# New instruction orders on four engines of a fused decoder layer, and 50 fewer filler matmuls on TensorE

## The chip, the cores and the metric

The kernel runs on one core of one Trainium2 chip. The metric is the time of one execution on the device in microseconds. The kernel before took 176.56 us, the median of three runs from 176.40 to 177.32 us.

## The reference

One decoder layer works on `x` of 4 rows by 256 positions by 128 features. It has three parts, and each ends in a residual sum and a layer norm.

```
# 1: gated linear recurrence with ternary weights and 8-bit activations ("bitlinear")
x = rmsnorm(hidden_states, attn_norm_w)
i = bitlinear(x, w_i)
f = jax.nn.sigmoid(bitlinear(x, w_f))
f = lower_bound + (1.0 - lower_bound) * f
i = swish(i) * (1.0 - f)
o = hgrn_scan(i, f)                       # h = f_t * h + i_t over the positions
o = rmsnorm(o, g_norm_w) * swish(bitlinear(x, w_g))
residual = bitlinear(o, w_o) + residual
y = bitlinear(rmsnorm(residual, mlp_norm_w), w_gate)
gate, y = jnp.split(y, 2, axis=-1)
return residual + bitlinear(swish(gate) * y, w_down)
# 2: attention over ctx_1024 (keys and values alike), with a padding mask, then @ W.T + b
# 3: mixture of 8 experts of 128 -> 512 -> 128, top 2 by a router, every expert computed for every position
h = jax.nn.gelu(jnp.einsum('td,edh->eth', xf, W1) + b1[:, None, :], approximate=False)
expert_out = jnp.einsum('eth,ehd->etd', h, W2) + b2[:, None, :]
out = jnp.einsum('etd,te->td', expert_out, weights)
```

`bitlinear` divides each position by the root of its mean square, scales it by its largest magnitude, rounds it to 8 bits, multiplies by a weight rounded to -1, 0 or 1, and scales back.

## The kernel before

The 4 rows are split into two units of two rows, that is four tiles of 128 positions each. Each unit goes through the steps of part 1 by itself. From the down projection on, the work goes in three late pieces: row 0, row 1, and rows 2 and 3 together. The experts are 17 items: expert 0 for row 0, expert 0 for row 1, experts 1 to 7 for unit 0, and experts 0 to 7 for unit 1.

Each engine has its own queue and takes its instructions strictly in the order in which the program lists them. That order is written by hand in a table, `ORDER`, with one string for each of the engines PE, ACT, DVE and Pool. A word such as `in_q:0` names a step and its unit. The same word can stand in the strings of several engines, and each engine then does its own part of that step. Semaphores hold an engine where it needs another's result. So the table decides only what stands behind a waiting instruction.

The words that matter here are these.

- `in_u`, `in_var`, `in_q`, `in_deq`: the first norm. `in_u` multiplies by the norm weight (`u`) and sums squares on ACT, `in_var` makes the variance on DVE (L1032 to L1048) and its root on Pool (L646), `in_q` quantises (L1056 to L1070) and transposes (L1436), and `in_deq` spreads the scale over the columns on PE (L1462) and copies it on ACT (L783).
- `means`, `mean_w`, `round`, `turn_w`: the ternary weights. `means` is a sum of magnitudes on DVE (L941, L944, L946) and a sum over partitions on PE, `mean_w` makes scales (L952 to L967), `round` rounds on ACT (L728) and clips on DVE (L974), and `turn_w` transposes on PE and moves the result on ACT. Part 0 is `w_i` and `w_f`, part 1 is `w_g` and `w_o`, part 2 is `w_gate` and `w_down`.
- `if`, `sigmoids`, `g`, `swish`, `scan`, `gain`, `o`, `out_var`, `out_q`, `res`: the recurrence and its output. `mlp_q`, `gate0` to `gate3`, `zsq`, `z_var`, `z_inv`, `quant_z`, `z_q`, `down`: the gated product and its projection. `x1`, `scores`, `softmax`, `turn`, `attend`, `ln2`, `x2`: the attention.
- `gram`, `sum_w`, `total_w`, `root_w`, `scale_w`: norms of the expert weights. `whigh:m:n` (ACT, L756) and `wlow:m:n` (DVE, L1018) split the n-th pair of experts of weight m (0 is `W1`, 1 is `W2`) into a high and a low half in fp16.
- `fc1:n:c` and `fc2:n:j`: the products of item n on PE (L1641 to L1646, and L1670 to L1674). `gelu:n:c` is L883 on ACT. `high` and `low` split the activations from item 5 on. `combine:n` adds an item's result on DVE.
- `warm:n`: n matmuls of zeros (`idle`) into a bank that nothing reads, L1625. They only keep TensorE at work.

The loads are issued by the SP and ACT queues and are the same in both kernels.

Of the kernel before, what the change touches and what calls it, by code (L numbers as in the profile page):

```python
# [152 lines left out]
def made_by(where, n, c):  # L153
# [15 lines left out]
        fc1:0:2 res:1 fc1:0:3 fc1:1:0 router:0 fc1:1:1 fc2:0:0 fc1:1:2 fc1:1:3 fc2:0:1 fc1:2:0 fc2:1:0 fc1:2:1
        turn_gates:0 fc1:2:2 fc1:2:3 bias2:0 fc2:1:1 fc1:3:0 fc1:3:1 fc2:2:0 fc2:2:1 mlp_q:1 fc2:2:2 gate0:1 gate1:1  # L170
        fc1:3:2 fc1:3:3 fc2:2:3 gate2:1 fc1:4:0 fc1:4:1 gate3:1 fc2:3:0 fc2:3:1 fc1:4:2 fc1:4:3 fc2:3:2 fc2:3:3
        fc2:4:0 z_q0:1 z_q1:1 z_q2:1 z_q3:1 fc1:5:0 fc1:5:1 down:2 fc1:5:2 fc2:4:1 fc1:5:3 fc1:6:0 fc2:4:2 fc2:4:3
        fc1:6:1 x1:2 fc1:6:2 fc1:6:3 scores:2 fc1:7:0 fc1:7:1 turn:2 fc2:5:0 attend:2 fc2:5:1 fc1:7:2 fc1:7:3
        fc2:5:2 fc1:8:0 fc2:5:3 fc1:8:1 fc1:8:2 x2:2 fc1:8:3 fc2:6:0 fc2:6:1 fc2:6:2 fc1:9:0 fc1:9:1 fc2:6:3 fc1:9:2
        fc1:9:3 fc2:7:0 fc2:7:1 fc1:10:0 router:1 fc2:7:2 fc1:10:1 fc1:10:2 fc2:7:3 fc1:10:3 fc1:11:0 fc2:8:0
        fc2:8:1 fc2:8:2 fc1:11:1 fc1:11:2 fc2:8:3 fc1:11:3 fc1:12:0 fc2:9:0 fc2:9:1 turn_gates:1 fc2:9:2 fc1:12:1
        fc2:9:3 fc1:12:2 fc1:12:3 bias2:1 fc2:10:0 fc1:13:0 fc2:10:1 fc1:13:1 fc2:10:2 fc2:10:3 fc1:13:2 fc1:13:3
        fc2:11:0 fc1:14:0 fc2:11:1 fc2:11:2 fc2:11:3 fc1:14:1 fc1:14:2 fc2:12:0 fc2:12:1 fc1:14:3 fc2:12:2 fc2:12:3
# [3 lines left out]
        in_u:0 round:0 turn_w:0 round:1 in_u:1 round:2 in_q:0 in_deq:0 turn_w:1 sigmoids:0 g:0 in_deq:1 in_q:1 o:0
        out_var:0 ctx:0 ctx:1 turn_w:2 out_q:0 turn_small g:1 res:0 mlp_var:0 sigmoids:1 mlp_q:0 gate0:0 gate1:0
        gate2:0 gate3:0 zsq0:0 zsq1:0 zsq2:0 zsq3:0 whigh:0:0 whigh:1:0 quant_z:0 z_q0:0 z_q1:0 z_q2:0 z_q3:0 o:1
        whigh:0:1 out_var:1 x1:0 softmax:0 x1:1 turn:0 whigh:1:1 softmax:1 turn:1 whigh:0:2 gelu_table out_q:1 x2:0
        x2_t:0 gelu:0:0 gelu:0:1 x2:1 gelu:0:2 x2_t:1 gelu:0:3 gelu:1:0 gelu:1:1 res:1 gelu:1:2 router:0 gelu:1:3
        mlp_var:1 gelu:2:0 gelu:2:1 turn_gates:0 gelu:2:2 gelu:2:3 whigh:1:2 whigh:1:3 whigh:0:3 gelu:3:0 gelu:3:1
# [1538 lines left out]
```

## Time and profile before

| what | value |
|---|---|
| median of three runs | 176.56 us |
| the profiled execution's own time | 177.44 us |
| its span, first to last instruction | 175.6 us |
| PE busy | 160.7 us, 92% |
| ACT busy | 134.1 us, 76% |
| DVE busy | 132.9 us, 76% |
| Pool busy | 71.1 us, 40% |
| fillers on PE (L1625) | 140, busy 28.2 us |
| granted clock of TensorE over the span | 0.996 |

The profiled execution is 1.84 us longer than its span, and 0.88 us longer than the median of the three runs. All times below that come from the trace count from the start of the span. A busy PE isn't PE at its peak, as matmuls are pipelined and their ends are modelled. The fillers are counted as busy too.

### The profile page before, as it was taken

How to read it: one execution, taken by the hardware profiler on the slowest of the kernel's cores; microseconds unless marked ns; L12 is line 12 of the kernel's file. 1: busy time of each engine (PE TensorE's matmuls, PEld its weight loads, DVE VectorE, ACT ScalarE, POOL GpSimd, SP SyncE). 2: the span in 40 equal slices, each digit the busy share in tenths (PEclk: the TensorE clock that was granted, in tenths of full speed). 3: DMA queues.
4: the chain of work that ended last, by engine and by line, in shares of the span. 5: the costliest groups of instructions: out<-in, count | busy, mean ns of one | idle time of the engine just before them, and what ended most of it. 6: DMA issues, size and time to landing. Idle time of an engine off the chain costs nothing.

```text
span 175.6 us, 4030 instructions
## 1 busy us (share of the span) xinstructions
PE 160.7 (92%) x1425; PEld 116.3 (66%) x1425; DVE 132.9 (76%) x433; ACT 134.1 (76%) x319; POOL 71.1 (40%) x76
## 2 busy tenths in 40 slices
...
DMA packets 11141, 7.17 MB, mean 41 GB/s; under 512 B 906, under 2 KB 10098, under 8 KB 11122
## 3 DMA queue, kind: packets, MB, share of 16 engines
...
q10 hardware_dynamic: 960, 0.46, 1.0%
...
HBM read 6.40 MB, written 0.52 MB: 39 GB/s over the span
## 4 chain that ended last, share of the span: by engine, by line
PE 68%; DVE 16%; ACT 8%; issue 3%; DMA 3%; POOLq 0%; POOL 0%; DVEq 0%; ACTq 0%
PE Y L1670 8%; PE H L1641 8%; PE H L1646 8%; PE H L1642 8%; PE Y L1672 6%; PE Y L1674 6%; PE Y L1673 6%; ACT junk L763 3%; DMA xt<-in_x 3%; PE Y L1625 2%; PE B L1436 1%; PE A L1551 1%; DVE q_d L1070 1%; PE A L1593 1%; PE A L1538 1%
## 5 line engine op out<-in xcount | busy, mean ns | idle before, releaser
L883 ACT ACTIVATE hid<-H,b_T,w_in_scale 128x512 f32<-128x512 f32 (+1 forms) x64 | 46.9, 759 | 11.3 <-PE H L1646 9.1
L697 POOL TENSOR_TENSOR wide<-hid,h_hi 128x512 f16<-128x512 f32 x35 | 41.6, 1212 | 20.6 <-ACT h_hi L891 13.1
L1672 PE MATMUL Y<-w_hi,h_hi 128*128 128x128 f16 x176 | 30.8, 219 | 0.0
L1673 PE MATMUL Y<-w_lo,h_hi 128*128 128x128 f16 x176 | 30.8, 219 | 0.0
L1674 PE MATMUL Y<-w_hi,wide 128*128 128x128 f16 x176 | 30.8, 219 | 0.0
L1625 PE MATMUL Y<-idle 128*128 128x384 bf16 x140 | 28.2, 342 | 0.0
L1641 PE MATMUL H<-x_hi,w_hi 128*128 128x512 f16 (+1 forms) x64 | 23.9, 373 | 0.1
L1646 PE MATMUL H<-x_lo,w_hi 128*128 128x512 f16 (+1 forms) x64 | 23.8, 372 | 0.0
L1642 PE MATMUL H<-x_hi,w_lo 128*128 128x512 f16 (+1 forms) x64 | 23.8, 372 | 0.0
L1306 DVE TENSOR_TENSOR wide<-hid,h_hi 128x512 f16<-128x512 f32 x13 | 11.2, 865 | 13.0 <-ACT h_hi L891 13.0
L891 ACT ACTIVATE h_hi<-hid 128x512 f16<-128x512 f32 x32 | 18.6, 621 | 2.2 <-PE Y L1674 2.1
L1625 PEld LDWEIGHTS Y<-idle 128*128 128x128 bf16 x140 | 14.4, 106 | 8.8 <-issue 2.4
L1672 PEld LDWEIGHTS Y<-w_hi,h_hi 128*128 128x128 f16 x176 | 17.3, 98 | 2.7
L1673 PEld LDWEIGHTS Y<-w_lo,h_hi 128*128 128x128 f16 x176 | 17.2, 98 | 2.5
L1674 PEld LDWEIGHTS Y<-w_hi,wide 128*128 128x128 f16 x176 | 17.2, 98 | 0.0
L1670 PEld LDWEIGHTS Y<-w_sb,hid 128*128 128x128 f32 x128 | 15.6, 192 | 1.1 <-ACT hid L883 0.2
L1670 PE MATMUL Y<-w_sb,hid 128*128 128x128 f32 x128 | 16.2, 276 | 0.0
L1324 DVE SCALAR_TENSOR_TENSOR acc<-Y,gate_s,acc 128x128 f32<-128x128 f32 x44 | 12.3, 342 | 2.4 <-PE Y L1674 1.8
L1646 PEld LDWEIGHTS H<-x_lo,w_hi 128*128 128x128 f16 x64 | 6.3, 98 | 7.1
L650 POOL TENSOR_TENSOR rstd<-lnv,minus_half 128x2 f32<-128x2 f32 (+1 forms) x6 | 4.9, 818 | 14.6 <-DVE lnv L1088 14.6
L1018 DVE SCALAR_TENSOR_TENSOR w_lo<-w_sb,w_up,w_hi 128x1024 f16<-128x1024 f32 x8 | 10.0, 1281 | 0.0
L1641 PEld LDWEIGHTS H<-x_hi,w_hi 128*128 128x128 f16 x64 | 6.3, 99 | 4.1 <-ACT hid L883 1.2
...
## 6 DMA issues: line engine op xcount, KB each, us to landing
...
```

The lines of the kernel that those rows point to most:

```text
L697: v.tensor_tensor(h_lo[:, n % 2, c, 0:cols], hid[:, n % 2, c, 0:cols], h_hi[:, n % 2, c, 0:cols], ALU.subtract).then_inc(h_lo_pool, 1)
L883: a.activation(hid[:, n % 2, c, 0:cols], fc1_bank(n, c)[:, 0:cols], ACT.Gelu, scale=w_in_scale[:, g, 0, l:l + 1], bias=b1_T[:, e * CHUNKS ...
L891: a.activation(h_hi[:, n % 2, c, 0:cols], hid[:, n % 2, c, 0:cols], ACT.Copy).then_inc(h_hi_act, 1)
L1324: v.scalar_tensor_tensor(acc[:, t, :], bank, gate[:, t, e:e + 1], acc[:, t, :], ALU.mult, ALU.add).then_inc(combined, 1)
L1625: t_.matmul(warm, idle[:, 0:P], idle[:, 0:3 * P], start=True, stop=True)
L1641: t_.matmul(bank, w_hi[0][:, e, cols], x_hi, start=True, stop=False)
L1642: t_.matmul(bank, w_lo[0][:, e, cols], x_hi, start=False, stop=False)
L1646: t_.matmul(bank, w_hi[0][:, e, cols], x_lo, start=False, stop=True).then_inc(fc1_done, 1)
L1670: last = t_.matmul(bank, hid[:, n % 2, c, cols], w_sb[1][:, e, rows], start=(c == 0), stop=(c == CHUNKS - 1))
L1672: t_.matmul(bank, h_hi[:, n % 2, c, cols], w_hi[1][:, e, rows], start=(c == 0), stop=False)
L1673: t_.matmul(bank, h_hi[:, n % 2, c, cols], w_lo[1][:, e, rows], start=False, stop=False)
L1674: last = t_.matmul(bank, h_lo[:, n % 2, c, cols], w_hi[1][:, e, rows], start=False, stop=(c == CHUNKS - 1))
```

## The change

Only the table `ORDER` changes. Every step is still there once on each engine, in another order, and the numbers behind `warm` are smaller: 140 fillers become 90. Ahead of `if:0` there are 45 before and 15 after, and ahead of `out_q:0` 75 and 39. From the diff, the first line of PE's string:

```diff
-        warm:13 means:0 warm:9 turn_w:0 means:1 warm:17 means:2 warm:5 in_q:0 in_deq:0 turn_w:1 warm:1 if:0 warm:7
+        warm:9 means:0 warm:3 turn_w:0 means:1 warm:1 means:2 warm:1 in_q:0 in_deq:0 warm:1 if:0 turn_w:1 warm:9 g:0
```

TensorE from its first instruction to the second unit's turn, before. `idle` marks a filler, `wabs` the weights' means, `wraw` the rounded weights, `q_d` the quantised activations and `ctx` the attention's keys.

```order
L1625 MATMUL Y<-idle 128x384 x13
L1398 MATMUL Y<-wabs,ones 128x2
L1625 MATMUL Y<-idle 128x384 x9
L1408 MATMUL H<-ident,wraw 128x128 x2
L1398 MATMUL Y<-wabs,ones 128x2
L1625 MATMUL Y<-idle 128x384 x17
L1398 MATMUL Y<-wabs,ones 128x2
L1625 MATMUL Y<-idle 128x384 x5
L1436 MATMUL A<-ident,q_d 128x128 x4
L1462 MATMUL B<-ident,deq_in 128x128 x4
L1408 MATMUL H<-ident,wraw 128x128 x2
```

The same place after:

```order
L1625 MATMUL Y<-idle 128x384 x9
L1398 MATMUL Y<-wabs,ones 128x2
L1625 MATMUL Y<-idle 128x384 x3
L1408 MATMUL H<-ident,wraw 128x128 x2
L1398 MATMUL Y<-wabs,ones 128x2
L1625 MATMUL Y<-idle 128x384
L1398 MATMUL Y<-wabs,ones 128x2
L1625 MATMUL Y<-idle 128x384
L1436 MATMUL A<-ident,q_d 128x128 x4
L1462 MATMUL B<-ident,deq_in 128x128 x4
L1625 MATMUL Y<-idle 128x384
```

The 44 fillers ahead of the first transpose of `q_d` have become 14. The second transpose of weights now stands behind the products of `if:0`, and nine fillers follow it, ahead of `g:0`.

VectorE (DVE) in the first norm, before. The rows begin behind the scales of `w_i` and `w_f`.

```order
L974 TENSOR_SCALAR wraw<-wraw 128x128 x2
L1032 TENSOR_SCALAR peakq_in<-peak_in 128x4
L1041 TENSOR_SCALAR tail_in<-ssx_in 128x4
L1048 SCALAR_TENSOR_TENSOR var_in<-ssu_in,tail_in 128x4
L952 TENSOR_SCALAR wmean<-Y 128x2
L957 RECIPROCAL wscale<-wmean 128x2
L944 TENSOR_REDUCE wabs<-wraw 128x1
L946 TENSOR_REDUCE wabs<-wraw 128x1
L954 TENSOR_SCALAR wmean<-Y 128x1
L955 TENSOR_SCALAR wmean<-Y 128x1
L957 RECIPROCAL wscale<-wmean 128x2
L1056 SCALAR_TENSOR_TENSOR step_in<-root_in,peakq_in 128x4
```

The same place after:

```order
L1032 TENSOR_SCALAR peakq_in<-peak_in 128x4
L1041 TENSOR_SCALAR tail_in<-ssx_in 128x4
L1048 SCALAR_TENSOR_TENSOR var_in<-ssu_in,tail_in 128x4
L974 TENSOR_SCALAR wraw<-wraw 128x128 x2
L941 TENSOR_REDUCE wabs<-wraw 128x2
L944 TENSOR_REDUCE wabs<-wraw 128x1
L946 TENSOR_REDUCE wabs<-wraw 128x1
L952 TENSOR_SCALAR wmean<-Y 128x2
L957 RECIPROCAL wscale<-wmean 128x2
L1056 SCALAR_TENSOR_TENSOR step_in<-root_in,peakq_in 128x4
```

The variance has gone ahead of the clip, and the scales of the last two weights (L954, L955), which wait for PE's sum, have gone behind the quantising. On Pool, `in_var:0` has gone ahead of `in_u:1`.

ScalarE (ACT) where the attention ends and the experts begin, before. `qT_d` is the second unit's `out_q:1`, `x_hi` the high half of the experts' input, `w_hi` a high half of expert weights and `hid` a GELU.

```order
L756 ACTIVATE w_hi<-w_sb,w_up 128x1024
L898 ACT_TABLE_LOAD
L898 ACTIVATE gelu_idle<-ones 128x1
L768 ACTIVATE qT_d<-B 128x512
L868 ACTIVATE x_hi<-H 128x256
L871 ACTIVATE x_T<-H 128x256
L883 ACTIVATE hid<-A,b_T,w_in_scale 128x256
L883 ACTIVATE hid<-H,b_T,w_in_scale 128x256
L868 ACTIVATE x_hi<-H 128x256
```

The same place after:

```order
L756 ACTIVATE w_hi<-w_sb,w_up 128x1024
L898 ACT_TABLE_LOAD
L898 ACTIVATE gelu_idle<-ones 128x1
L868 ACTIVATE x_hi<-H 128x256
L871 ACTIVATE x_T<-H 128x256
L883 ACTIVATE hid<-A,b_T,w_in_scale 128x256
L756 ACTIVATE w_hi<-w_sb,w_up 128x1024
L883 ACTIVATE hid<-H,b_T,w_in_scale 128x256
L868 ACTIVATE x_hi<-H 128x256
```

`out_q:1` has left this place, and goes behind the first GELU of item 1. A high half of weights now stands between the first GELU and the second.

Three moves on DVE bear on the middle as well. `mlp_q:0` stood behind `gram:0 vw:0`, and now stands behind `vw:0 vw:1 gram:0`. `scale_w:0` has left the run of `gate`s and `zsq`s of unit 0. `wlow:0:2 wlow:0:3` now stand among the `gate`s of unit 1 and `wlow:1:0` ahead of its `quant_z`; none stood there before.

## Rows read from the trace of the kernel before

**Rows 1.** The page's chain that ended last, by engine.

```profile
PE 68%; DVE 16%; ACT 8%; issue 3%; DMA 3%; POOLq 0%; POOL 0%; DVEq 0%; ACTq 0%
```

**Rows 2.** Busy time by stage: stretch and length, then busy us (instructions), clock, DMA.

```profile
64.90:167.35 102.45, 101.58 (x987) 77.02 (x988) 74.83 (x218) 85.78 (x160) 50.10 (x43) 1.00 0.02 4
```

**Rows 3.** PE in order of time: start us, us, line, tiles, count.

```profile
3.39 4.04 PE L1625 MATMUL Y<-idle 128*128 128x384 bf16 x13
...
7.40 1.62 PE L1625 MATMUL Y<-idle 128*128 128x384 bf16 x9
...
15.86 1.06 PE L1462 MATMUL B<-ident,deq_in 128*128 128x128 f32 x8
...
23.14 0.93 PE L1488 MATMUL A<-ident,deq_bc 128*128 128x128 f32 x4 [0.31 <-DVE deq_bc L1144]
```

**Rows 4.** DVE in order of time, from the first means to the first scan.

```profile
7.60 0.41 DVE L941 TENSOR_REDUCE wabs<-wraw 128x2 f32<-128x256 f32 x1
...
8.93 1.65 DVE L974 TENSOR_SCALAR wraw<-wraw 128x128 f32<-128x128 f32 x2
...
10.85 0.16 DVE L1048 SCALAR_TENSOR_TENSOR var_in<-ssu_in,tail_in 128x4 f32<-128x4 f32 x1
...
11.41 0.93 DVE L944 TENSOR_REDUCE wabs<-wraw 128x1 f32<-128x768 f32 x1
12.26 0.51 DVE L946 TENSOR_REDUCE wabs<-wraw 128x1 f32<-128x352 f32 x1
...
14.77 0.87 DVE L1070 TENSOR_SCALAR q_d<-u,inv_in 128x128 f32<-128x128 f32 x4
...
22.30 1.27 DVE L1144 TENSOR_TENSOR_SCAN deq_bc<-wide 128x256 f32<-128x256 f32 x2
```

**Rows 5.** Pool in order of time, in the first norm.

```profile
9.24 1.26 POOL L657 TENSOR_TENSOR u<-xt,norm_w 128x512 f32<-128x512 f32 x1
11.09 1.04 POOL L646 TENSOR_TENSOR root_in<-var_in,half 128x4 f32<-128x4 f32 x1 [0.59 <-DVE var_in L1048]
```

**Rows 6.** The page's loads: size, median us from issue to landing.

```profile
wraw<-in_L_attn_w_gate SPq DMA_DIRECT2D x1, 32.0 KB, 5.7
```

**Rows 7.** ACT in order of time, first rounding of part 2 and first tanh.

```profile
14.65 1.59 ACT L728 ACTIVATE wraw<-wraw,round_up,wscale 128x768 f32<-128x768 f32 x2
...
18.91 0.72 ACT L786 ACTIVATE wide<-wide,half_mean 128x512 f32<-128x512 f32 x1 [1.08 <-DVE wide L1121]
```

**Rows 8.** DVE in order of time, unit 0's MLP and the end of attention.

```profile
37.32 0.50 DVE L1056 SCALAR_TENSOR_TENSOR step_mlp<-root_mlp,peakq_mlp 128x4 f32<-128x4 f32 x1
...
43.85 0.17 DVE L994 TENSOR_SCALAR w_power<-w_norm 128x4 int32<-128x4 int32 x1
...
44.34 0.94 DVE L1209 TENSOR_REDUCE peak_z<-wide 128x1 f32<-128x352 f32 x2
...
61.76 0.87 DVE L1070 TENSOR_SCALAR q_d<-u,ginv 128x128 f32<-128x128 f32 x4
```

**Rows 9.** ACT in order of time, ahead of the experts.

```profile
61.34 1.14 ACT L756 ACTIVATE w_hi<-w_sb,w_up 128x1024 f16<-128x1024 f32 x1
...
63.90 0.58 ACT L768 ACTIVATE qT_d<-B 128x512 bf16<-128x512 f32 x1
64.38 0.38 ACT L868 ACTIVATE x_hi<-H 128x256 f16<-128x256 f32 x1
```

**Rows 10.** PE, transposes of `mlp_q:1` (order of time), and `z_q0:1` (the chain).

```profile
80.92 0.60 PE L1436 MATMUL B<-ident,q_d 128*128 128x128 f32 x4
...
92.85 0.33 PE A L1524 x3
```

**Rows 11.** DVE in order of time, unit 1's gated product to its quantising.

```profile
83.25 0.52 DVE L1199 SCALAR_TENSOR_TENSOR wide<-wide,A 128x352 f32<-128x352 f32 x1 [0.46 <-ACT wide L826]
...
91.85 0.72 DVE L1219 TENSOR_SCALAR wide<-wide,inv_z 128x352 f32<-128x352 f32 x2
...
92.62 3.67 DVE L1018 SCALAR_TENSOR_TENSOR w_lo<-w_sb,w_up,w_hi 128x1024 f16<-128x1024 f32 x3
```

More of the change, by code:

```diff
@@ L169 @@
[L169 to L178, printed above, removed]
@@ L179 @@
-        fc1:15:0 fc2:13:0 fc2:13:1 fc2:13:2 fc1:15:1 fc1:15:2 fc2:13:3 fc1:15:3 fc1:16:0 fc2:14:0 fc2:14:1 fc1:16:1
+        warm:9 means:0 warm:3 turn_w:0 means:1 warm:1 means:2 warm:1 in_q:0 in_deq:0 warm:1 if:0 turn_w:1 warm:9 g:0
+        in_q:1 in_deq:1 ctx:0 o:0 if:1 ctx:1 turn_w:2 warm:1 g:1 warm:14 out_q:0 turn_small warm:1 res:0 vw:0 vw:1
+        gram:0 warm:12 sum_w:0 warm:1 mlp_q:0 warm:1 gate0:0 gate1:0 warm:2 gate2:0 gate3:0 gram:1 o:1 warm:11
+        z_q0:0 z_q1:0 z_q2:0 z_q3:0 down:0 warm:1 down:1 warm:11 x1:0 warm:1 scores:0 sum_w:1 warm:3 x1:1 turn:0
@@ new lines @@
+        scores:1 attend:0 warm:1 turn:1 warm:1 attend:1 warm:1 x2:0 warm:2 fc1:0:0 fc1:0:1 fc1:0:2 x2:1 warm:2
+        fc1:0:3 out_q:1 fc1:1:0 router:0 fc1:1:1 fc2:0:0 res:1 fc1:1:2 fc1:1:3 fc2:0:1 fc1:2:0 fc1:2:1 fc2:1:0
+        fc2:1:1 turn_gates:0 fc1:2:2 fc1:2:3 bias2:0 fc1:3:0 fc1:3:1 mlp_q:1 fc1:3:2 gate0:1 gate1:1 fc2:2:0 fc2:2:1
+        fc1:3:3 gate2:1 fc2:2:2 fc2:2:3 gate3:1 fc1:4:0 fc2:3:0 fc1:4:1 fc2:3:1 fc1:4:2 fc2:3:2 fc1:4:3 fc1:5:0
+        fc2:3:3 fc1:5:1 z_q0:1 z_q1:1 z_q2:1 z_q3:1 fc2:4:0 down:2 fc2:4:1 fc1:5:2 fc1:5:3 fc2:4:2 fc2:4:3 fc1:6:0
@@ L180 @@
+        fc1:13:2 fc1:13:3 fc2:11:2 fc2:11:3 fc1:14:0 fc2:12:0 fc1:14:1 fc1:14:2 fc2:12:1 fc2:12:2 fc2:12:3 fc1:14:3
+        fc1:15:0 fc2:13:0 fc2:13:1 fc1:15:1 fc1:15:2 fc2:13:2 fc2:13:3 fc1:15:3 fc1:16:0 fc2:14:0 fc2:14:1 fc1:16:1
         fc2:14:2 fc2:14:3 fc1:16:2 fc1:16:3 fc2:15:0 fc2:15:1 fc2:15:2 fc2:15:3 fc2:16:0 fc2:16:1 fc2:16:2 fc2:16:3""",
     "ACT": """
[L182 to L183 removed]
@@ L184 @@
[L184 to L187, printed above, removed]
-        mlp_q:1 gate0:1 gelu:3:2 gate1:1 gelu:3:3 gate2:1 gelu:4:0 gate3:1 gelu:4:1 zsq0:1 zsq1:1 zsq2:1 zsq3:1
```

64 lines of the change are left out of this document (36 added, 28 removed).

## The prediction

> **What bounds the kernel now.** I read the chain of waits first. It runs mostly over PE (68%), with DVE at 16% and ACT at 8% [rows 1]. PE's share alone doesn't tell what a new order is worth, since 140 of its matmuls are fillers, so I split the span by stage. From the first product of the experts, at 64.90 us, to the last one, PE is busy for 101.58 of 102.45 us [rows 2]. That stage is as long as PE's work, and an order can only shift it or tear holes in it. Behind it stands a tail of 8.2 us (175.6 less 167.35), whose order doesn't change. So the time is the moment at which the experts start, plus 102.45, plus 8.2, plus the 1.84 us that lie around the span. Ahead of 64.90 the engines wait for each other by turns, and there I followed the timelines of DVE, ACT, Pool and PE side by side, from one handover to the next.
>
> **Part A: the loads and the first norm.** Before, DVE reaches the variance of unit 0 at 10.85, behind two clips that take 1.65 us, and starts quantising (`q_d`) only at 14.77, because the scales of `w_gate` and `w_down` stand ahead and wait for PE's sum [rows 4]. Pool's root is ready at 12.13, or 2.6 us early [rows 5].
>
> After, with the durations of before: the first scales begin 0.33 us earlier, as the reduction of 7.60 has moved behind them, and end at 8.6. The variance ends at about 8.85. The clips wait for ACT's roundings and end at 9.45. The moved reduction (0.33) ends at 9.8. The two long reductions go from 11.41 to 12.77 before, which is 1.36, and so end at 11.2. Two scales and three small instructions take 0.7. Then `q_d` starts at 11.9, or 2.85 earlier. Pool can't start before 9.24 and its root takes 1.04, so it is ready at 10.3 and hides.
>
> Two things could spoil this. The tail of `w_gate` must have landed: it is issued at 4.2 and takes 5.7 [rows 6], so it lands at 9.9, 0.1 us late for a reduction at 9.8. And the first clips could be slow. Their 1.65 us before stand beside Pool's product `u` from 9.24 to 10.50 [rows 4, 5], and one clip alone is 0.22. After, Pool makes its root there, and the product falls beside DVE's reductions. I price the clips at 0.22 each. If a root slowed them as the product did, 1.2 us of this part would go. Against that speaks `q_d` of 61.76, which takes its usual 0.87 beside the end of a root on Pool [rows 8].
>
> The Trainium skill, in "SBUF — State Buffer", says that a VectorE operation that uses two ports and a GpSimd operation lock each other out for a whole instruction, and that reductions never contend. The slow clip agrees, with 1.65 us for two instead of 0.44. By the rule as worded a root of one number per row would lock too, and the saving would then be 1.2 smaller.
>
> Next come the scale columns on PE. They end at 16.92 before [rows 3] and at about 14.0 after, at the pace of before. ACT has squares and a rounding to do first and copies them by 14.65. It then rounds part 2 in 1.5, which used to stand ahead [rows 7]. The first tanh starts at 16.15 and not at 18.91. DVE has unit 1's quantising in between until 18.65, so the scan starts at 19.9 and not at 22.30 [rows 4]: **2.4 us saved**. On PE, the transposes of unit 1 and of `ctx` then lie ahead of `o:0` and end at about 20.2, just in time.
>
> From there to `out_q:0` nothing is lost. ACT now has `sigmoids:1` (three instructions of some 0.65) there, which fill its wait for the root.
>
> **Part B: unit 0's MLP.** `mlp_q:0` starts on DVE at 37.32 before and its first instruction is slow, 0.50 instead of 0.15, beside Pool's sum [rows 8]. After, three blocks of 0.68, 0.68 and 1.4 stand ahead of it and not two. That costs 0.7 and gives back the slow 0.35: **0.4 lost**. In the gated product, the five small instructions from 43.85 to 44.34 have gone [rows 8]. Of their 0.49, ACT's squares let 0.3 through: **0.3 saved**. The rest swaps equals: `scan:1 gain:1` (1.9 us) against `vw:1 total_w:0 swish:1`, and `key_masks` with `scale_w:0` (1.7 us) against `scan:1 gain:1`.
>
> **Part C: the start of the experts.** The last to arrive is ACT's `x_hi`. It starts at 64.38, when ACT is done with `out_q:1` from 63.90 [rows 9]. That step leaves: **0.5 saved**. DVE loses its `q_d` of 0.87 there too [rows 8], so ACT, with its table load, stays last.
>
> But a `w_hi` of 1.14 us [rows 9] now stands between the first GELU and the second, and behind it wait the second unit-row's `x_hi`, its low half, the router and the fourth product. PE has only `out_q:1` (0.44) and two fillers to put there. I take the whole **1.15 as lost**. The bounds are 0.5, if GELUs were late anyway, and 1.6, if `out_q:1` doesn't fit into the hole.
>
> **Part D: inside the saturated stage.** Three `w_lo` now stand on DVE between the first gate of unit 1 and its quantising. Three take 3.67 [rows 11]. From the first gate to the quantising it was 8.60 (83.25 to 91.85) and becomes about 12.3. PE has 11.93 us of work from `mlp_q:1` to `z_q0:1` before [rows 10]. After, it has eight products of `fc1` at 0.65, eight of `fc2` at 0.89, four gates at 0.3 and a transpose of 0.44, or 13.95. The first gate comes 2.1 behind `mlp_q:1`, so the first tile to transpose is ready at 2.1 + 12.3 + 0.4 = 14.8 or, with ACT's waits taken out, 14.4. PE would wait for 0.5 to 0.9: **0.6 lost**, bounds 0 and 1.4.
>
> **Fillers.** Those removed cost nothing in themselves: PE waited at each of these places or had been idle. What they may do is to hold the clock, which is the first rival.
>
> **Sum.** -2.4 + 0.4 - 0.3 - 0.5 + 1.15 + 0.6 = -1.05 us. The profiled execution of 177.44 becomes 176.4. The median of three runs is 0.88 lower, so 176.56 becomes 175.5.
>
> **The rivals.** *First, the clock rises late.* The granted clock is listed as 1.00 from the beginning, but the fillers tell more. Thirteen of them start 0.31 us apart until 7.4, which is 384 columns at 1.2 GHz, and nine 0.16 apart behind that, which is 2.4 GHz [rows 3]. PE had been at work without a break since 1.7. After, the first nine fillers end at 6.3, and then PE has little to do until 12. If the clock isn't up by then, the eight scale matmuls take 1.8 instead of 0.9, and the tanh starts at about 17.3. PE then has `if:0`, `turn_w:1`, nine fillers of 0.32 and unit 1's transposes ahead of `o:0`. With the clock rising between 18 and 21, in that unbroken run, `o:0` starts at 21.3 to 22.9 and not at 23.14. Part A saves 0.3 to 1.8, and the time is 175.9 to 177.6, say 176.6.
>
> The Trainium skill, in "TensorE: Matmul & The Clock Gate", says that the low clock is the default and that only activity releases it. The thirteen and the nine fillers agree, with 0.31 and 0.16 us.
>
> *Second, slower: the clock stays low past `o:0`.* Then PE comes to `o:0` at 24.1 (20.3 when the fillers end, 0.45 for `g:0`, 0.9, 1.8 and 0.9 for transposes), 1.0 late where I counted 2.4 early. The sum is +2.35 and the time 178.9. It decides from a rise later than some 21.5 us. For it speaks that 30 of 45 early fillers are gone, against it that the run from 16 on has no hole.
>
> *Third, the planned gain comes whole.* Parts C and D lose nothing, since the `w_hi` fits where GELUs wait for PE and DVE is quicker to the quantising. Then the sum is -2.8 and the time 173.8. PE's lack of holes before [rows 2] speaks for such room; the 1.14 on ACT's own path speaks against.
>
> *Fourth, the first clips or `w_gate` are late* by 1.2: 176.7.
>
> **How the numbers follow.** I give my forecast 0.43, the first rival 0.25, the second 0.11, the third 0.13 and the fourth 0.08. What can be told from no change here is about 0.5%, or 0.88 us, so faster is below 175.7 and slower above 177.4. Faster: two thirds of the forecast, the third rival and a little of the first, 0.44. Slower: the second rival, a quarter of the first, some of the forecast and the fourth, 0.22. The rest, 0.34, is no change. The range of 173.8 to 178.0 reaches from the third rival to well into the gap ahead of the second. The forecast's own range, by the bounds of parts C and D, is 174.3 to 176.7.
>
> **What would show it.** Right: `q_d` of unit 0 at about 11.9, the first scan at 19.9, `x_hi` at about 61.5 (64.38 less 2.9), a hole on PE behind the first products of item 0, and a wait for DVE ahead of `z_q0:1`. The fillers' distance tells of the clock: 0.32 in the nine ahead of `g:0` would be the first rival. Wrong would be a start of the experts that isn't earlier by 2 us or more, or a stage of the experts that isn't longer than 102.45 by one to two.

## The result: 1% slower, and the profile after

The changed kernel takes 178.22 us (median of 6 runs, 178.08 to 178.92) against 176.66 us of the kernel before (176.40 to 177.69, 6 runs). The ratio is 1.0101, with an interval of 1.0076 to 1.0126. The prediction said 175.5 us, with a range of 173.8 to 178.0, and the largest share of its chance, 0.44, on "faster". It was wrong: the kernel became slower, and the time lies just outside the range.

The profiled execution took 178.15 us, its span is 176.4 us, and the granted clock 0.972. First the page's clock row (40 slices of 4.4 us), then the table of stretches as in [rows 2].

```profile
PEclk9956999999999999999999999999999999999996
```

```profile
6.00:8.00 2.00, 0.81 (x6) 0.44 (x5) 1.68 (x4) 1.85 (x13) 0.00 (x0) 1.00 1.12 306
8.00:10.00 2.00, 0.64 (x5) 0.29 (x2) 1.79 (x16) 1.36 (x7) 0.96 (x2) 0.85 0.97 290
10.00:12.00 2.00, 1.27 (x7) 0.79 (x6) 1.97 (x8) 1.56 (x10) 1.89 (x2) 0.50 0.54 158
12.00:14.00 2.00, 2.00 (x10) 1.73 (x11) 1.81 (x9) 2.00 (x11) 0.00 (x0) 0.50 0.76 255
14.00:16.00 2.00, 1.64 (x8) 1.05 (x6) 1.21 (x10) 1.09 (x3) 0.53 (x1) 0.50 1.08 342
16.00:18.00 2.00, 1.90 (x12) 1.24 (x13) 1.37 (x3) 2.00 (x4) 0.48 (x1) 0.94 1.11 336
...
62.97:168.06 105.09, 102.80 (x993) 77.40 (x993) 75.09 (x227) 87.64 (x162) 50.61 (x43) 1.00 0.02 4
```

Two things stand in these rows. TensorE has its low clock (0.50, or 1.2 GHz) from 10 to 16 us, where the kernel before has 1.00. And the experts' stage is 105.09 us long, where it was 102.45 [rows 2]. The profiled execution is 0.71 us longer than that of before: the stage starts at 62.97 and not at 64.90, which is 1.93 earlier, and it is 2.64 longer.

PE at the beginning, in order of time; it answers to [rows 3].

```profile
3.38 2.92 PE L1625 MATMUL Y<-idle 128*128 128x384 bf16 x9
7.49 0.38 PE L1398 MATMUL Y<-wabs,ones 128*128 128x2 f32 x2 [1.19 <-DVE wabs L941]
7.73 0.65 PE L1625 MATMUL Y<-idle 128*128 128x384 bf16 x3
9.74 0.66 PE L1408 MATMUL H<-ident,wraw 128*128 128x128 f32 x2 [1.36 <-DVE wraw L974]
...
13.40 1.91 PE L1462 MATMUL B<-ident,deq_in 128*128 128x128 f32 x8
```

The three fillers at 7.73 take 0.65, so the clock was up by then, as before. The clock fell behind them: PE was busy for 0.81 us of the stretch from 6 to 8 and for 0.64 of the next. The eight scale matmuls then take 1.91 instead of 1.06 [rows 3].

DVE, Pool and ACT in the first norm, in order of time; they answer to [rows 4], [rows 5] and [rows 7].

```profile
6.15 0.69 DVE L1101 TENSOR_TENSOR u<-xt,norm_w 128x512 f32<-128x512 f32 x1 [5.30 <-DMA xt<-in_x]
...
9.29 0.16 DVE L1048 SCALAR_TENSOR_TENSOR var_in<-ssu_in,tail_in 128x4 f32<-128x4 f32 x1
9.37 0.35 DVE L974 TENSOR_SCALAR wraw<-wraw 128x128 f32<-128x128 f32 x2
...
12.15 0.87 DVE L1070 TENSOR_SCALAR q_d<-u,inv_in 128x128 f32<-128x128 f32 x4
...
9.61 1.04 POOL L646 TENSOR_TENSOR root_in<-var_in,half 128x4 f32<-128x4 f32 x1 [0.29 <-DVE var_in L1048]
...
17.36 0.72 ACT L786 ACTIVATE wide<-wide,half_mean 128x512 f32<-128x512 f32 x1
...
21.07 0.69 DVE L1144 TENSOR_TENSOR_SCAN deq_bc<-wide 128x256 f32<-128x256 f32 x1
```

The quantising starts at 12.15 (predicted 11.9), the first tanh at 17.36 (16.15) and the first scan at 21.07 (19.9).

Waits of PE inside the stage: in total, times, longest. Before, the same list for 64.90 to 167.35 held only `x_hi`, with 0.8.

```profile
PE A L1641 <- ACT x_hi L868: 1.1, 1, 1.1
PE H L1641 <- ACT hid L883: 0.8, 2, 0.4
PE A L1672 <- DVE wide L1306: 0.6, 1, 0.6
PE B L1443 <- DVE xt L1093: 0.5, 1, 0.5
PE A L1575 <- ACT x_T L854: 0.2, 1, 0.2
```

Four new waits of 0.2 to 0.5 stand here. Three of them lie around unit 2's attention, and there is none at `z_q0:1`, where the prediction had its 0.6. The wait for `wide` is that of the product which ends the stage. Before has it too, with the same 0.6, just behind the stretch.

### The profile page after: what moved, and what is told of

The parts are those of the page before. It is cut to its first block, busy times and chain, and to the rows that moved or that the text cites. A ratio compares the mean times of both kernels' runs of the same rounds, so it can differ in the third digit from the quotient of the medians.

```text
span 176.4 us, 3930 instructions
## 1 busy us (share of the span) xinstructions
PE 155.2 (88%) x1374; PEld 112.8 (64%) x1375; DVE 130.3 (74%) x433; ACT 134.2 (76%) x319; POOL 71.6 (41%) x76
## 4 chain that ended last, share of the span: by engine, by line
PE 59%; DVE 20%; ACT 9%; issue 5%; DMA 3%; POOL 2%; SPq 1%; POOLq 0%; DVEq 0%; another core or an unknown queue 0%; ACTq 0%
PE Y L1670 8%; PE H L1641 7%; PE H L1646 7%; PE H L1642 7%; PE Y L1672 5%; PE Y L1674 5%; PE Y L1673 5%; DMA wraw<-in_L_attn_w_f 3%; ACT junk L763 2%; PE B L1436 1%; ACT hid L883 1%; PE A L1551 1%; DVE bn L1083 1%; PE B L1576 1%; PE A L1576 1%
## 5 line engine op out<-in xcount | busy, mean ns | idle before, releaser
L697 POOL TENSOR_TENSOR wide<-hid,h_hi 128x512 f16<-128x512 f32 x35 | 42.4, 1227 | 26.4 <-DVE h_hi L1299 16.4
L883 ACT ACTIVATE hid<-H,b_T,w_in_scale 128x512 f32<-128x512 f32 (+1 forms) x64 | 46.4, 758 | 8.2 <-PE H L1646 7.9
L1306 DVE TENSOR_TENSOR wide<-hid,h_hi 128x512 f16<-128x512 f32 x13 | 10.5, 813 | 17.2 <-ACT h_hi L891 17.2
L1625 PE MATMUL Y<-idle 128*128 128x384 bf16 x90 | 20.2, 350 | 0.0
L1672 PEld LDWEIGHTS Y<-w_hi,h_hi 128*128 128x128 f16 x176 | 17.3, 98 | 2.7
L1625 PEld LDWEIGHTS Y<-idle 128*128 128x128 bf16 x90 | 9.8, 112 | 5.1 <-issue 1.7
```

Source lines behind the costliest of these rows:

```text
L697: v.tensor_tensor(h_lo[:, n % 2, c, 0:cols], hid[:, n % 2, c, 0:cols], h_hi[:, n % 2, c, 0:cols], ALU.subtract).then_inc(h_lo_pool, 1)
L883: a.activation(hid[:, n % 2, c, 0:cols], fc1_bank(n, c)[:, 0:cols], ACT.Gelu, scale=w_in_scale[:, g, 0, l:l + 1], bias=b1_T[:, e * CHUNKS ...
L1625: t_.matmul(warm, idle[:, 0:P], idle[:, 0:3 * P], start=True, stop=True)
L1672: t_.matmul(bank, h_hi[:, n % 2, c, cols], w_hi[1][:, e, rows], start=(c == 0), stop=False)
```

## The experiments

All are the same program with another table `ORDER`. "Start" is the first product of the experts, "stage" the time from there to the last item's first product of `A`, both from the profiled execution. In some of these kernels the same lines have a number lower by one. Where a recorded expectation speaks of "the old number" of the first fillers, the kernel has 13, 9, 5 and 5 of them, and not the 13, 9, 17 and 5 of before.

| kernel | start | stage | median us | ratio to before, interval |
|---|---|---|---|---|
| before | 64.90 | 102.45 | 176.66 | 1 |
| changed | 62.97 | 105.09 | 178.22 | 1.0101, 1.0076 to 1.0126 |
| f1: before, fewer fillers | 65.06 | 102.43 | 177.57 | 1.0049, 1.0023 to 1.0076 |
| f2: changed, 18 fillers more | 61.65 | 105.10 | 177.10 | 1.0029, 0.9998 to 1.0060 |
| h1: new front, old rest | 63.66 | 102.43 | 176.51 | 0.9973, 0.9948 to 0.9998 |
| h2: old front, new rest | 65.03 | 105.09 | 179.84 | 1.0159, 1.0113 to 1.0204 |
| h4: h1, 18 fillers more | 62.30 | 102.44 | 175.39 | 0.9948, 0.9909 to 0.9987 |

### The fillers by themselves: f1 and f2

```diff
-        warm:13 means:0 warm:9 turn_w:0 means:1 warm:17 means:2 warm:5 in_q:0    (before)
+        warm:9 means:0 warm:3 turn_w:0 means:1 warm:1 means:2 warm:1 in_q:0      (f1)
-        warm:9 means:0 warm:3 turn_w:0 means:1 warm:1 means:2 warm:1 in_q:0      (changed)
+        warm:13 means:0 warm:9 turn_w:0 means:1 warm:5 means:2 warm:5 in_q:0     (f2)
```

> The kernel before, with only the four counts of fillers ahead of in_q:0 lowered as in the changed kernel (13, 9, 17, 5 become 9, 3, 1, 1). Theory (the thinned fillers let TensorE fall to its low clock between 9.7 and 16 us): the granted clock shows 0.5 somewhere ahead of in_deq:0, the eight spread matmuls of L1462 take about 1.9 us instead of 1.06, and the time rises by 0.7 to 1.2 us over before, to about 177.6 us. Rival (fillers only pad waits, and the clock in the changed kernel fell for the sake of its order): the clock stays at 1.00 and the time stays at 176.6 us.

> The changed kernel with more fillers at the same four places (13, 9, 5, 5 instead of 9, 3, 1, 1). Theory (low clock costs part of the first stage's saving): the granted clock stays at 1.00, L1462 is back at 1.06 us, the first scan moves from 21.07 to about 20.1, and the time falls by 0.8 to 1.0 us, from 178.2 to about 177.3 us. Rival (the scan is gated by ACT's and DVE's own queues): the scan moves by less than 0.3 and the time by less than 0.3 us.

Taking the fillers out of the kernel before costs 0.49%, or 0.9 us (interval 0.4 to 1.3). The clock falls with the old order too, so it wasn't the new order that made it fall. This is f1 where before had 1.00:

```profile
10.00:12.00 2.00, 0.34 (x1) 0.00 (x0) 1.97 (x5) 1.14 (x4) 1.77 (x2) 0.50 0.73 207
```

Its eight scale matmuls take 1.91 as well. Giving 18 of them back to the changed kernel brings 1.1 us in the medians and 1.3 in the profile. This is f2 in the stretch where the changed kernel had 0.50, and its eight scale matmuls:

```profile
10.00:12.00 2.00, 1.57 (x11) 0.90 (x12) 1.93 (x8) 1.81 (x12) 1.61 (x2) 1.00 0.58 170
```

```profile
12.98 1.06 PE L1461 MATMUL B<-ident,deq_in 128*128 128x128 f32 x8
```

The clock stays at 1.00, the matmuls take 1.06, the first tanh starts at 16.06 (predicted 16.15) and the scan at 19.74 (19.9). So part A was right but for the clock. In f2 the stage is as long as in the changed kernel, so the clock is the smaller part of what went wrong.

### Front and rest: h1, h2 and h4

h1 follows the new table up to `if:1` (PE), `o:0` (ACT, DVE) and `gain:0` (Pool) and the old one from there. h2 is the reverse. h4 is h1 with the fillers 13, 9, 5, 5 of f2.

```diff
-        PE: ... if:0 warm:7 ... if:1 | ctx:0 warm:18 ctx:1 turn_w:2 ...          (before)
+        PE: ... if:0 turn_w:1 warm:9 g:0 ... if:1 | warm:18 ctx:1 turn_w:2 ...   (h1, h4)
```

> The new orders up to the output gate of unit 0 (if:1 on TensorE, o:0 on ACT and DVE, gain:0 on Pool), and the orders of before for all that follows. Theory (the front's saving of 1.2 us is real, and the loss sits wholly in the later orders): the experts start 1.2 us earlier than before and stay as long as before, 175.4 us. Rival (any earlier start is lost again in the experts' stage, which waits for something with a fixed time): 176.6 us.

> The orders of before up to the output gate of unit 0, and the new orders for all that follows. Theory (front saves 1.2, the rest costs 2.8): about 179.4 us, 1.2 above the changed kernel. Rival (the front's saving is lost later anyway): 178.2 us, as the changed kernel.

> The new orders up to the output gate of unit 0 with fillers 13, 9, 5, 5 at the first four places, and the orders of before for all that follows. Theory (with the clock high the front saves the 2.4 us of part A, and the later orders of before lose nothing): 174.6 to 175.4 us. Rival (the experts' stage gives back what comes earlier than 1.2 us): 176.3 us, as without the fillers.

The stage is 102.43 to 102.45 with the old order and 105.09 to 105.10 with the new one, whatever stands ahead of it and whenever it starts. The loss of 2.65 us is made by the order, and not by the clock. h1's start is 1.24 us earlier than that of before, yet by the ratio it is only 0.5 us faster. Its 176.51 is nearer to its rival's 176.6 than to the expected 175.4, but not by the rival's mechanism, as the stage kept its 102.43; the section on the fork comes back to this. h2 took 179.84 where 179.4 was expected. From its first scan (22.45) to its start it needs 42.58, as before does (42.60), where the changed kernel needs 41.90: the new order ahead of the experts saves its 0.7 only behind the new front. Why it doesn't behind the old one wasn't looked into. h4 keeps the good half and beats both kernels.

### Mending the new order in two places: c1, c2 and c3

```diff
-        ACT: gelu:0:0 whigh:0:2 gelu:0:1 ... gelu:2:3 whigh:0:3
+        ACT: gelu:0:0 gelu:0:1 ... gelu:2:3 whigh:0:2 whigh:0:3                  (c1)
-        ACT: gelu:6:2 softmax:2 turn:2 gelu:6:3      PE: fc1:6:2 scores:2 fc1:6:3      DVE: turn:2 high:6:3 ln2:2
+        ACT: gelu:6:2 gelu:6:3 softmax:2 turn:2      PE: fc1:6:2 fc1:6:3 scores:2      DVE: turn:2 ln2:2 high:6:3   (c2)
```

c3 has both and f2's fillers.

> The changed kernel with one step moved on ACT alone: whigh:0:2 from between the first two GELUs to just ahead of whigh:0:3. Theory (part C, its 1.14 us hold up x_hi of row 1, its low half, the router and the fourth product): the wait of 0.45 us on TensorE at 65.3 and the late router go, and the time falls by 0.9 to 1.1 us, to about 177.2 us. Rival (the step costs the same wherever ACT does it, since the experts' stage is as tight later): within 0.3 us of the changed kernel, 178.2 us.

> The changed kernel with the last GELU of item 6 (gelu:6:3) moved back ahead of the softmax on ACT, with fc1:6:3 ahead of scores:2 on TensorE and high:6:3 behind ln2:2 on DVE. Theory (ACT does this GELU only behind the transposes of the probabilities, so TensorE waits 0.35 to 0.55 us for it at 109.6, and DVE stands 2.35 us at high:6:3 with the layer norm queued behind it, which TensorE waits for at 114.9): both waits go, 1.0 to 1.2 us less, 177.1 us. Rival (the softmax starts later by the GELU's 0.75 us and returns it): within 0.3 us of 178.2 us.

> The changed kernel with three edits together: fillers 13, 9, 5, 5 at the first four places, whigh:0:2 later, and gelu:6:3 ahead of the softmax. Theory (three separate losses of 1.1, 1.0 and 1.1 us that add up): about 175.1 us, 1.6 below the kernel before. Rival (one hides behind another, as TensorE's work is the bound): 176 us.

The stages are 105.53, 104.50 and 104.95; the ratios 1.0131 (1.0091 to 1.0171), 1.0069 (1.0042 to 1.0095) and 1.0043 (1.0009 to 1.0077). c1 was expected at 177.2 us and took 179.03. Its stage is 0.44 longer than the changed kernel's. The cast moved away from the first GELU now lies beside another, and PE waits there:

```profile
79.35 0.39 PE L1640 MATMUL H<-x_hi,w_hi 128*128 128x512 f16 x1 [0.71 <-ACT hid L882]
```

The hole behind the first products hardly shrank, since `out_q:1` on PE came up against DVE's `q_d` instead. c2 removed its three holes. Counted from one PE start to the next, beyond the usual distance, they were 1.5 us (0.38, 0.51 and 0.64; the list of waits has 0.22, 0.35 and 0.47), and of this only 0.6 came back. The softmax, now behind one more GELU, starts 0.58 later in the stage, and PE's transposes of `prob` are drawn out behind it: from the first to the next product they take 1.64 (105.70 to 107.34) instead of 0.96 (105.69 to 106.65). c3 was expected at 175.1 us, the sum of three savings, and took 177.17. So a hole can't be read as its own price: once mended, the next late engine shows.

### Putting single parts into the old order: g1, g2 and g3

```diff
-        ACT: gelu_table out_q:1 x2:0 ... gelu:1:0 gelu:1:1 res:1 gelu:1:2 router:0 gelu:1:3
+        ACT: gelu_table x2:0 ... gelu:1:0 out_q:1 gelu:1:1 gelu:1:2 router:0 gelu:1:3 res:1     (g1; PE and DVE likewise)
-        ACT: turn:1 whigh:0:2 gelu_table ... gelu:0:0 gelu:0:1
+        ACT: turn:1 gelu_table ... gelu:0:0 whigh:0:2 gelu:0:1                                  (g2)
-        ACT: gelu:6:2 gelu:6:3 softmax:2 turn:2      DVE: turn:2 ln2:2 high:6:3
+        ACT: gelu:6:2 softmax:2 turn:2 gelu:6:3      DVE: turn:2 high:6:3 ln2:2                 (g3)
-        PE: fc1:6:2 fc1:6:3 scores:2 fc1:7:0 fc1:7:1 turn:2 fc2:5:0 attend:2
+        PE: fc1:6:2 scores:2 fc1:6:3 fc2:5:0 turn:2 fc1:7:0 attend:2 fc1:7:1                    (g3)
```

> The kernel before, and of the change only this: the quantising of the attention's output of unit 1 (out_q:1, with its residual res:1) is moved from ahead of the experts' stage into it, at the places where the changed kernel has it on ScalarE, VectorE and TensorE. Theory (the move only pays its price at another place): the first product of the experts comes 0.5 us earlier than in the kernel before (64.4 instead of 64.9), and the stage, 102.4 in the kernel before, grows by 0.7 to 1.1, because TensorE waits once more at its beginning for VectorE; total +0.3 to +0.6. Rival (the move is free, the growth of the stage lies in unit 2's edits alone): stage 102.4 to 102.6 and total -0.3 to -0.5.

> The kernel before, with one instruction moved: the cast whigh:0:2 of ScalarE stands behind the first GELU of the experts' stage instead of ahead of the stage. The prediction priced this at +1.15 inside the stage, between 0.5 and 1.6, with what ScalarE's queue ahead of the stage gets back. Theory: the first product of the experts does not come earlier (VectorE decides when it starts) and the stage grows by 0.2 to 0.5, since TensorE has other products ready while ScalarE casts; total +0.2 to +0.5. Rival (the prediction's price): stage +1.15, total +1.0 to +1.2.

> The kernel before, with unit 2's neighbourhood in the changed kernel's order: on ScalarE gelu:6:3 stands behind turn:2, on TensorE fc1:6:3 and fc2:5:0 stand between scores:2 and turn:2 and fc1:7:0, fc1:7:1 behind them, on VectorE high:6:3 stands ahead of ln2:2. Theory (this neighbourhood makes the larger part of the stage's growth): the first product of the experts stays at 64.9 and the stage grows by 1.0 to 1.6 through three holes on TensorE around 100 to 115 us; total +1.0 to +1.6. Rival (those holes only swallow slack that would show later anyway, as the run that took them out of the changed kernel and gained 0.6 instead of 1.5 suggests): stage +0.3 to +0.6, total the same.

| kernel | start | stage | ratio, interval |
|---|---|---|---|
| g1 | 63.67 | 104.76 (+2.31) | 1.0130, 1.0101 to 1.0160 |
| g2 | 64.78 | 103.48 (+1.03) | 1.0071, 1.0044 to 1.0098 |
| g3 | 63.80 | 104.73 (+2.28) | 1.0130, 1.0103 to 1.0157 |

g2 is the prediction's price for part C: 1.15 was said, 1.03 measured, against my own lower expectation before the run. g1 and g3 cost more than expected (2.31 where 0.7 to 1.1 was said, 2.28 where 1.0 to 1.6 was). In g1 `res:1` also stands behind the router. DVE's first gate step starts at 72.19, takes 1.25 beside Pool's product (71.16 to 73.40), and PE waits for the gates:

```profile
75.00 0.60 PE L1546 MATMUL B<-ident,gate_w 128*8 128x128 f32 x4 [1.34 <-DVE gate_w L1253]
```

In g3 PE waits 1.50 us for DVE's `wide` at 106.24, because `fc2:5:0` has been pulled forward. The three stages add up to 5.6 more, against 2.64 in the changed kernel, so g1 and g3 cost more alone than there. That its other edits make room for them is the likely reason, but was not tested.

### Where along the order: k1 to k5

As single edits don't add up, five kernels follow the whole new table to a point and the old one from there, all with f2's fillers. k1 to k4 end ever later, and k5, made last, ends between k3 and k4. Between h4 and f2 they form a curve. The seam of k2, as an example:

```diff
-        PE: ... fc2:1:1 turn_gates:0 | fc1:2:2 fc1:2:3 bias2:0 fc1:3:0 fc1:3:1 mlp_q:1 fc1:3:2 gate0:1   (changed)
+        PE: ... fc2:1:1 turn_gates:0 | fc1:2:2 fc1:2:3 bias2:0 fc1:3:0 fc1:3:1 fc2:2:0 fc2:2:1 mlp_q:1   (k2)
```

> The changed kernel's order up to the start of the experts' stage and the order before from there, with the old number of the first fillers. Beside the fastest kernels so far it has the new order in unit 0's MLP (part B of the prediction, priced at +0.1) and out_q:1 inside the stage. Theory (the stage's growth is made in several places, and out_q:1 with its neighbours in the new order is only the first): first product at 61.7 to 62.3, stage 103.0 to 103.6, ratio to the kernel before 0.995 to 1.000. Rival (out_q:1's move alone makes nearly all of it, as it did in the old order, +2.3): stage 104.5 or more.

> The changed kernel's order up to the gates of unit 0 (about 72 us), the order before from there, with the old number of the first fillers. It adds to the kernel before it in this series whigh:0:2 between the first two GELUs, and the new order of unit 1's residual and out_q:1. Theory: stage 103.4 to 104.2, as part C of the prediction priced 1.15 for its whigh and the changed kernel showed holes of about 0.5 plus 0.44 of moved work there. Rival (the beginning costs nothing, unit 2's neighbourhood all): stage 102.4 to 103.0.

> The changed kernel's order up to the quantising of unit 1's gated product (about 92 us), the order before from there, with the old number of the first fillers. It adds part D, the three w_lo ahead of that quantising. Theory (part D costs nothing): stage equal to that of the kernel before it in this series within 0.2. Rival (the prediction's price for part D): +0.6, bounds 0 and 1.4.

> The changed kernel's order up to unit 2's attention (about 115 us), the order before from there, with the old number of the first fillers. It adds unit 2's neighbourhood, with gelu:6:3 behind softmax:2 and turn:2 on ScalarE. Theory (this is the second large part): +1.1 to +1.6 over the kernel that ends at 92 us, and stage 104.8 to 105.2, so that nothing is left for the order behind 115 us. Rival (only the swallowed slack counts): +0.6 or less, with the rest made behind 115 us.

> The changed kernel's order up to unit 2's first transposes (x1:2, about 100 us), the order before from there, with the old number of the first fillers, and w_lo 1:3 left between low:5:3 and high:6:1 on VectorE as in the new order. Theory (the second part of the growth is the new order around unit 2's attention, gelu:6:3 behind softmax:2 above all): stage 103.7 to 104.0, as in the kernel that follows the new order to the gates of unit 0 alone. Rival (it is the w_lo carried over, which makes VectorE late whatever stands around it): stage 104.6 to 105.1, as in the changed kernel with gelu:6:3 put back (104.5).

| kernel | new order up to | start | stage | median us | ratio, interval |
|---|---|---|---|---|---|
| h4 | 20 us | 62.30 | 102.44 | 175.39 | 0.9948, 0.9909 to 0.9987 |
| k1 | start of the experts | 63.61 | 102.43 | 176.42 | 0.9986, 0.9957 to 1.0015 |
| k2 | gates of unit 0, 72 us | 61.81 | 103.75 | 175.79 | 0.9950, 0.9917 to 0.9983 |
| k3 | quantising of unit 1's MLP, 92 us | 61.88 | 104.88 | 176.85 | 1.0012, 0.9981 to 1.0043 |
| k5 | transposes of unit 2, 100 us | 62.01 | 103.71 | 175.80 | 0.9953, 0.9923 to 0.9984 |
| k4 | unit 2's attention, 115 us | 61.94 | 105.49 | 177.55 | 1.0057, 1.0025 to 1.0088 |
| f2 | end | 61.65 | 105.10 | 177.10 | 1.0029, 0.9998 to 1.0060 |

The stages of h4, k2, k5 and f2 (length, PE busy):

```profile
62.30:164.74 102.44, 101.56 (x987) 77.00 (x988) 74.85 (x218) 85.78 (x160) 50.11 (x43) 1.00 0.02 4
```

```profile
61.81:165.56 103.75, 102.51 (x992) 77.28 (x993) 76.80 (x227) 87.18 (x162) 49.95 (x43) 1.00 0.02 4
```

```profile
62.01:165.72 103.71, 102.45 (x993) 77.38 (x994) 77.44 (x227) 87.17 (x162) 49.72 (x43) 1.00 0.02 4
```

```profile
61.65:166.75 105.10, 102.81 (x993) 77.41 (x993) 74.19 (x227) 87.63 (x162) 50.70 (x43) 1.00 0.02 4
```

**Up to 72 us: +1.31.** Some 0.6 of it isn't waiting but work: the four transposes of `out_q:1` (0.44) and one filler (0.16) used to stand ahead of the stage and now stand in it. k2's start is 0.5 earlier than h4's, although its first load and its `q_d` came 0.4 later. From the first scan to the start it is 0.7 shorter (41.91 against 42.61), and g4 below, in which only `out_q:1` leaves ACT's path, has 0.5 of that. k1 shows the other face: with `out_q:1` on PE between `x2:0` and the first product, and DVE's part behind, the start came at 63.61, where I had expected 62.3 at most, and the stage kept its 102.43, where I had expected 103.0 or more.

**From 72 to 100 us: nothing** (k5 less k2: -0.04). The three `w_lo` cost nothing. But k3, which has them and then the old order, pays 1.13, where I had expected at most 0.2. It keeps the third remaining `w_lo` between the quantising and unit 2's transposes, where the new order puts that one off, and PE finds DVE late:

```profile
100.76 0.44 PE L1442 MATMUL B<-ident,q_d 128*128 128x128 f32 x2 [1.09 <-DVE q_d L1092]
```

**From 100 us on: +1.39** (f2 less k5). The old order around unit 2's attention, with the late `w_lo` left in, loses nothing, and k5's expectation of 103.7 to 104.0 was met with 103.71. So it is this order and not the work carried into it. In the changed kernel, DVE and then PE show why:

```profile
109.57 0.43 DVE L1299 CAST h_hi<-hid 128x512 f16<-128x512 f32 x1 [2.35 <-ACT hid L883]
```

```profile
102.19 0.28 PE L1575 MATMUL A<-padded 128*128 128x256 bf16 x1 [0.22 <-ACT x_T L854]
...
109.59 0.39 PE L1641 MATMUL H<-x_hi,w_hi 128*128 128x512 f16 x1 [0.35 <-ACT hid L883]
```

ACT makes the softmax between two table loads of 1.28 us each. `gelu:6:3` used to stand ahead of it and now stands behind the second load. DVE's cast of it, listed ahead of `ln2:2`, holds DVE for 2.35 us, and PE has one product (`fc1:6:2`) instead of two to hide ACT's work ahead of the scores. Behind 115 us nothing more is lost. From the transposes of `x2:2` to its end the stage takes 53.20 in f2 and 51.85 in k5, which has two products of `fc1` (0.65 each) ahead of these transposes that f2 has behind them. k4 goes back to the old order there. I had expected 104.8 to 105.2 of it, and its 105.49 is 1.78 above k5 and 0.39 above f2, with one more wait of 0.2 for a GELU just behind its seam. What in this neighbourhood costs how much wasn't taken apart further. c2 put `gelu:6:3` back and gained 0.6 of it.

### The fastest one: g4

```diff
-        ACT: gelu_table out_q:1 x2:0 x2_t:0      (h4)
+        ACT: gelu_table x2:0 out_q:1 x2_t:0      (g4)
```

> The changed kernel's beginning with the old number of fillers and the old order from there (the fastest kernel so far), with one instruction of ScalarE moved: out_q:1 behind x2:0. Theory: x2:0 stands on the path to the experts' first product and out_q:1 does not, so the first product comes up to 0.5 us earlier and the stage keeps 102.4 to 102.7; total 0 to -0.5 against that kernel, a ratio to the kernel before of 0.992 to 0.995. Rival: VectorE's own row, in which out_q:1 stays where it is, waits for ScalarE's out_q:1, so that it comes out 0.3 to 1.0 us slower than that kernel.

g4 takes 175.06 us, a ratio of 0.9918 (0.9896 to 0.9940). Counted from its own `q_d` (12.31 against 11.64), its start is 0.5 earlier than h4's, and its stage is 0.46 longer (102.90), so the profile makes the two equal. Their intervals overlap. Both are faster than both kernels.

### A fork in the old beginning

In the kernels with the old front, the time from `u` of unit 0 to its quantising isn't constant:

| kernel | `u` starts | clips | `q_d` starts | from one to the other |
|---|---|---|---|---|
| g3 | 5.40 | 0.52 | 13.24 | 7.84 |
| g1 | 5.63 | 0.57 | 13.60 | 7.97 |
| f1 (1 filler in the place of 17) | 5.65 | 0.52 | 13.71 | 8.06 |
| before | 6.01 | 1.65 | 14.77 | 8.76 |
| h2 | 6.07 | 1.53 | 14.90 | 8.83 |
| g2 | 6.18 | 1.63 | 14.92 | 8.74 |

DVE of g3 in the first norm, then its PE:

```profile
8.46 0.52 DVE L974 TENSOR_SCALAR wraw<-wraw 128x128 f32<-128x128 f32 x2
...
9.28 1.21 DVE L1048 SCALAR_TENSOR_TENSOR var_in<-ssu_in,tail_in 128x4 f32<-128x4 f32 x1
```

```profile
9.35 2.92 PE L1625 MATMUL Y<-idle 128*128 128x384 bf16 x17
12.11 0.36 PE L1398 MATMUL Y<-wabs,ones 128*128 128x2 f32 x2
```

When the load comes early, the clips are through before Pool's product, which then slows `var_in` instead (1.21 for 0.16). When it comes late, a clip is slow, the weights' transposes are late, and behind them stand 17 fillers of 2.92 us in all. On the late branch, in the kernel before, they run from 10.96 to 13.72, though the reduction whose sum stands behind them began at 12.26 and took 0.51 [rows 4]:

```profile
10.96 2.92 PE L1625 MATMUL Y<-idle 128*128 128x384 bf16 x17
13.72 0.28 PE L1398 MATMUL Y<-wabs,ones 128*128 128x2 f32 x2
```

So the late branch costs 0.8 to 1.0 us (8.74 to 8.83 against the 7.84 and 7.97 of g3 and g1), and the execution profiled before was on it. The same shows in the times: g2 and h2, on the late branch, were profiled at 178.35 and 180.25 against medians of 177.45 and 179.84; g1 and g3, on the early one, at 178.52 and 178.67 against 178.43 and 178.60. That the median execution of before was on the early branch is inferred from these, as only one execution of each kernel has a trace. It would also explain h1, whose 1.24 are counted from the one execution of before that lay 0.88 above its median. In the new front this way takes 5.9 to 6.65 us in all 13 profiles, and a late load costs nothing there: 5.91 with `u` at 6.37, 5.98 and 6.65 with `u` at 5.66.

## Why the prediction was wrong, step by step

The forecast missed by 2.7 us. Three steps account for it.

**The subtraction at the end of the sum, 0.95.** "The median of three runs is 0.88 lower" was carried over to the changed kernel as if it were the profiler's. But the changed kernel's own profiled execution, 178.15, is no longer than its median, 178.22. What the runs show in place of a constant is the fork: the profiled execution of before was on its late branch. Part A's 2.4 us were measured against that late branch: on the early one the first tanh starts at 17.81 to 18.17 and not at 18.91 [rows 7], so 0.7 to 1.1 of them weren't there to be saved in a run on that branch.

**The start, 0.87.** It was to come 2.8 earlier and came 1.93 earlier. In part A 1.17 of the 2.4 were missing at the first scan, nearly all of it by the clock (from `q_d` to the scan it took 8.92, and 7.86 in f2), while the stretch from the scan to the experts gained 0.7 instead of 0.4. The step that failed is the paragraph on fillers, "those removed cost nothing in themselves", which left the clock out of the sum: PE had indeed waited in their places, but f1 and f2 price them at 0.9 and 1.1 us. The first rival named this mechanism with a chance of 0.25, and had the scale matmuls (1.8 instead of 0.9 said, from start to start; 1.71 measured, and 1.91 with the end of the last) and the tanh (17.3 and 17.36) right. But it let the clock rise late, and the clock had risen as before and then fallen. The sign to look for was not the nine fillers ahead of `g:0`, which were fast (eight in 1.46), but the single ones at 10.56 and 12.19, 0.48 each. The second rival, a low clock past `o:0`, did not come: it was back at about 16 us.

The Trainium skill, in "TensorE: Matmul & The Clock Gate" (section "What's actually happening"), says that idling puts the array back on its low clock. The fall behind 8 us agrees in its direction, though PE was not idle throughout: it had work for 0.81 and 0.64 us of two stretches of 2 us. In f2, with 18 fillers more, the clock stayed at 1.00.

**The stage, 0.89.** It was to be 1.75 longer and is 2.64 longer, but from other places. Part C was about right: the `whigh` of 1.15 costs 1.03 by itself (g2), all of the new order up to 72 us costs 1.31, and the 0.5 saved ahead of it is there behind the new front (g4). Part D's 0.6 is wrong and should be 0. DVE took 11.48 from the first gate to the quantising (80.42 to 91.90) where the sum had 12.3, and PE had 14.24 of work where it had 13.95. PE's first transposes of `z_q0:1` came right behind the product ahead of them, and so the bound of 0 was the true one:

```profile
92.06 0.38 PE L1646 MATMUL H<-x_lo,w_hi 128*128 128x512 f16 x1
92.36 0.55 PE L1524 MATMUL A<-ident,wide 128*128 128x128 f32 x3
```

And the 1.39 from 100 us on, around unit 2's attention, was not in the sum at all. I followed the order there for no engine. "An order can only shift it or tear holes in it" was right, and the holes were only looked for in two places of three. In all, 1.15 + 0.6 = 1.75 stood in the sum, against 1.31 - 0.04 + 1.39 = 2.66 on the curve and 2.64 in the changed kernel.

**What held.** The clips: priced at 0.22 each, they took 0.35 for two, with Pool's product behind them; the fourth rival can go. The reductions behind them kept their durations beside Pool's root and product (0.95 and 0.51; 0.93 and 0.51 in [rows 4]). The Trainium skill, in "SBUF — State Buffer" (section "SBUF: two separate sides"), counts the exclusive lock against operations of VectorE that use two ports or read two inputs, and these reductions agree. Worked out for a root on Pool, as in the prediction, that rule would have made the saving 1.2 smaller. At the clips it found no full test, as they had started 0.24 ahead of the root. Elsewhere the traces speak against it. In the kernel before, a `w_lo`, which reads two tensors, ran beside a root, and neither was longer than usual (1.28 is the mean of eight `w_lo`, 1.01 the usual root). It is the same in the eight other profiles in which the two meet:

```profile
74.65 1.29 DVE L1018 SCALAR_TENSOR_TENSOR w_lo<-w_sb,w_up,w_hi 128x1024 f16<-128x1024 f32 x1
...
74.68 1.01 POOL L646 TENSOR_TENSOR root_mlp<-var_mlp,half 128x4 f32<-128x4 f32 x1 [4.78 <-DVE var_mlp L1048]
```

Beside Pool's products it is otherwise. A small instruction of the same norm (`step_in`, at 11.54) took 0.37 instead of 0.14 beside Pool's product of 10.62 to 11.88. The same happened twice inside the stage, where the sum had nothing for it: these are DVE rows of the changed kernel, each beside a product of Pool (70.68 to 71.95 and 75.19 to 76.45), and each ends when the product does. What they cost the whole isn't known.

```profile
71.13 0.87 DVE L1245 SCALAR_TENSOR_TENSOR eg<-tg,rden 128x32 f32<-128x32 f32 x1
...
75.25 1.22 DVE L1056 SCALAR_TENSOR_TENSOR step_mlp<-root_mlp,peakq_mlp 128x4 f32<-128x4 f32 x1 [1.12 <-POOL root_mlp L646]
```
